# VectorE's side work cut into 64-column pieces, two PSUM banks swapped, and TensorE's matmuls spread over all sixteen steps

## The chip, the cores and the metric

The kernel runs on one core of a Trainium2 chip. The metric is device time in microseconds (us) of one execution. Three runs of the kernel before took 1327.19, 1327.59 and 1330.32 us; the median is 1327.59 us.

## What is computed

The input x has 8 sequences of 512 tokens with 128 features. A recurrent layer with a residual is followed by a gated feed-forward layer with a residual; each layer normalises its input and its output:

```python
x = x + layernorm(recurrent(layernorm(x)))
x = x + layernorm(ffn(layernorm(x)))
```

The recurrent layer projects each token to keys, values, gates (beta), a query and four router logits, and then walks over the 512 tokens. For each of 4 blocks it holds a 32x32 state S:

```python
delta = v_t - einsum('bnij,bnj->bni', S, kn)
S_upd = tanh(beta_t[..., None] * S + delta[..., :, None] * kn[..., None, :])
S = (1 - w) * S + w * S_upd            # w: the router's weight, zero for two of four blocks
Sq = einsum('bnij,bj->bni', S, q_t)    # read out: Sq * Sq * sigmoid(Sq), mixed over blocks, W_out
```

The feed-forward layer is `silu(x@w1) * (x@w2)`, two 512x512 layers with GELU, and a projection back to 128. All is in float32.

## The kernel before

**Tiling.** The 128 partitions hold 8 sequences x 4 blocks x 4 groups of rows; each partition has 8 rows of 32 columns of S. The rows are cut into two parts, h = 0 with 3 rows (96 columns) and h = 1 with 5 rows (160 columns), so that one part computes while the other waits. Tokens are taken in 32 chunks of 16, so a chunk has 8 x 16 = 128 tokens, one for each partition in the token-wise work.

**Turns and steps.** A turn k walks through the 16 tokens of chunk k; `p` (0 to 15) is the step in it. Beside the recurrence, turn k does the token-wise work of other chunks: input normalisation of chunk k+3, projections of chunk k+2, router and keys of chunks k+2 and k+1, the sum over q (`sum_q`) and readout of chunk k-1, output projection of chunk k-1 and its norm (as chunk k-2 in the next turn), feed-forward of chunks k-2, k-3 and k-4. Turns run from -3 to 35; only turns 0 to 31 have a recurrence.

**One step of the recurrence** on VectorE, in program order (line numbers of the kernel before): `product(0)` L753, `add_decayed` of the token before L777, `retrieve(0)` L759, slot 0, `outer_product(0)` L769, `blend(1)` of the token before L787, slot 1, `product(1)` L753, slot 2, `retrieve(1)`, `blend(0)`, `outer_product(1)`. For part 0, TensorE adds beta*S to the outer product (L1058) and ScalarE takes the tanh (`squash`, L576); `blend(0)` waits for that. For part 1, VectorE adds (L777), ScalarE takes the tanh, and `blend(1)` waits. GpSimd makes beta*S (`decay`, L447) and the products with q (`state_q`, L438); ScalarE makes (1-w)*S (`keep`, L571).

**Slots.** `dve_between(p, slot, k)` (L932) puts the token-wise work of VectorE ("glue" below) into slots 0, 1 and 2 of each step, by conditions written by hand. Likewise `act_between`, `pool_between` and `pe_between` put an engine's token-wise work into step p; the tables `SUM_Q_AT`, `H1_AT`, `H2_AT` and `PROJECT_AT` (L1200) say which matmuls of a group run in which step. All engines run in program order and wait on semaphores; SP issues all the DMAs in the order of L385 to L412.

**PSUM.** Bank SQ holds the q sum, the readout's two intermediates, the output projection psY and the feed-forward's result psO. Bank Z holds the input projections, the two transposes and the feed-forward's up projection. Bank F holds gates and hidden layers.

**The lines that the change touches most.** The gate product takes 128 columns in slot 0 of each of steps 2 to 5 (L954: `slot == 0 and p in (2, 3, 4, 5)`); `norm_stats` (L805), `silu` (L826), `key_sums` (L831) and the two parts of `readout` (L791) each take 128 columns in one instruction. `gates` (L1083) issues two of its four matmuls in step 15 and two in step 0 of the next turn, `ups` (L1096) four in step 1, and `sum_q` (L1061) 32 in steps 2 to 7.

Of the kernel before, what the change touches and what calls it, by code (L numbers as in the profile page):

```python
# [10 lines left out]
def sandwich(nc, x, W_inT, W_kqrT, W_vT, W_betaT, b_beta, W_out_rows, w1T, w2T, h1T, h2T, w3T,  # L11
             w1_s, w2_s, h1_s, h2_s, w3_s, ident_in, out):
    B, T, D = x.shape
    P = 128
# [15 lines left out]
    with ExitStack() as ctx:  # L30
# [101 lines left out]
        cst = sb("cst", P, 4, 6)  # L132
# [31 lines left out]
        psY = tile_of(SQ, 0)  # L164
# [137 lines left out]
        def _(sync):  # L302
# [50 lines left out]
            def load_r(c):  # L353
                sync.wait_ge(r_stored, 16 * (c + 1))
                if c >= 2:
                    sync.wait_ge(G_ready[1], (c - 1) * CH)
                    sync.wait_ge(blended[1], (c - 1) * CH + 1)
                    sync.wait_ge(bo_ready, c - 1)
# [26 lines left out]
            for k in TURNS:  # L385
# [30 lines left out]
        def _(pool):  # L416
# [61 lines left out]
            def key_norms(part, c):  # L478
                cols = slice(part * (NB // 2), (part + 1) * (NB // 2))
                if part == 0:  # L480
                    pool.wait_ge(ss_ready, c + 1)
                    if c:
                        pool.wait_ge(rnrm_ready, c)
# [13 lines left out]
            def scale_weights(piece):  # L497
# [15 lines left out]
                else:  # L513
# [5 lines left out]
            SCALE_AT = ((0, 5), (0, 7), (0, 8), (0, 9), (0, 10), (0, 11), (0, 12), (0, 13), (1, 0), (1, 3), (1, 5), (1, 7),  # L519
                        (1, 8), (1, 9), (1, 10), (1, 11), (1, 12), (1, 13), (2, 3), (2, 5))  # L520

            def pool_between(p, k):
# [7 lines left out]
                if real(k + 3) and p == 1:  # L530
                    inv_sqrt(NORM_IN, k + 3)
                if real(k - 3) and p in (3, 5):
                    up_product((p - 3) // 2, k - 3)
                if real(k + 1):
                    if p == 4:
                        keys_normalized(k + 1)
                    if p == 6:
                        refill(k + 1)
                if real(k + 2) and p in (14, 15):
                    key_norms(p - 14, k + 2)  # L540
                if real(k - 4):
# [23 lines left out]
        def _(act):  # L565
# [83 lines left out]
            def sq_tanh_of(c):  # L649
                act.wait_ge(sq_psum, c + 1)  # L650
                if c:
                    act.wait_ge(sq_b_ready, c)
# [12 lines left out]
            def copy_up(c):  # L665
                act.wait_ge(up_psum, c + 1)
                nc.scalar.activation(up[:, :, :].rearrange("p m t -> p (m t)"), PS[:, Z, :], ACT.Copy
# [81 lines left out]
        def _(dve):  # L749
# [551 lines left out]
```

## Time and profile before

| | |
|---|---|
| median of three runs | 1327.59 us |
| profiled execution | 1326.88 us, of which the span from the first to the last instruction is 1325.1 us |
| VectorE (DVE) busy | 1227.8 us, 93% of the span, 5829 instructions |
| GpSimd (POOL) busy | 1004.1 us, 76% |
| TensorE (PE) matmuls busy | 999.4 us, 75% |
| ScalarE (ACT) busy | 848.9 us, 64% |
| mean granted TensorE clock | 0.922 of 2.4 GHz |
| first step's `blend(0)` / last step's `blend(0)` | 27.83 us / 1268.34 us |

How to read it: VectorE's instructions overlap at their ends, so the sum of their durations is more than the time they take up; what one instruction takes up is read from the distance of its start to the start of the next one. A step is the time from one `blend(0)` (S with 96 columns) to the next. The recurrence fills the span from 27.83 us on; before it lie 28 us of start-up and behind it some 57 us in which the last chunks go through readout and feed-forward.

### The profile page before, as it was taken

How to read it: one execution, taken by the hardware profiler on the slowest of the kernel's cores; microseconds unless marked ns; L12 is line 12 of the kernel's file. 1: busy time of each engine (PE TensorE's matmuls, PEld its weight loads, DVE VectorE, ACT ScalarE, POOL GpSimd, SP SyncE). 2: the span in 40 equal slices, each digit the busy share in tenths (PEclk: the TensorE clock that was granted, in tenths of full speed). 3: DMA queues.
4: the chain of work that ended last, by engine and by line, in shares of the span. 5: the costliest groups of instructions: out<-in, count | busy, mean ns of one | idle time of the engine just before them, and what ended most of it. 6: DMA issues, size and time to landing. Idle time of an engine off the chain costs nothing.

```text
span 1325.1 us, 28628 instructions
## 1 busy us (share of the span) xinstructions
PE 999.4 (75%) x6786; PEld 879.4 (66%) x6786; DVE 1227.8 (93%) x5829; ACT 848.9 (64%) x2728; POOL 1004.1 (76%) x2108
## 2 busy tenths in 40 slices
PE   3356677787877778877778877777887877787786
PEld 1245567676766767766667777667776766776686
DVE  4999999999999999999999999999999999999941
ACT  3565666666667666666666666766666676666531
POOL 3788778778887877788787778877777887777742
PEclk9987789989889998889899988989999898999899
DMA  4211111011111111111111111111111111111000
GB/s 121 86 30 29 32 23 31 22 31 33 33 30 29 30 23 31 32 34 26 33 30 23 31 32 34 27 32 28 26 30 32 34 27 30 27 23 31 4 8 7
DMA packets 163130, 41.53 MB, mean 31 GB/s; under 512 B 135313, under 2 KB 152977, under 8 KB 162961
## 3 DMA queue, kind: packets, MB, share of 16 engines
q1 hardware_dynamic: 162960, 39.71, 13.6%
q8 instruction: 54, 0.88, 0.3%
q14 instruction: 116, 0.94, 0.2%
HBM read 28.46 MB, written 9.11 MB: 28 GB/s over the span
## 4 chain that ended last, share of the span: by engine, by line
DVE 66%; issue 16%; PE 10%; ACT 6%; POOL 1%; DMA 1%; SPq 0%; DVEq 0%; POOLq 0%
DVE S L787 22%; DVE Pk L753 18%; DVE PS L769 9%; DVE PS L777 8%; ACT PS L576 5%; PE PS L1058 5%; PE PS L1067 3%; DVE delta L759 3%; DVE cst L807 1%; DVE gate_t L821 1%; DVE shift L815 1%; PE PS L1108 1%; DVE cmv L811 1%; DVE bo L800 0%; DVE PS L794 0%
## 5 line engine op out<-in xcount | busy, mean ns | idle before, releaser
L447 POOL TENSOR_TENSOR bS<-S,vb_ring 128x96 f32<-128x96 f32 (+1 forms) x1024 | 416.0, 406 | 250.3 <-DVE S L787 241.5
L576 ACT ACTIVATE PS<-PS 128x96 f32<-128x96 f32 (+1 forms) x1024 | 267.7, 261 | 342.8 <-PE PS L1058 206.7
L1058 PE MATMUL PS<-bS,ident 128*128 128x96 f32 x1024 | 260.6, 340 | 298.0 <-DVE PS L769 296.3
L571 ACT ACTIVATE G<-S,r_ring 128x96 f32<-128x96 f32 (+1 forms) x1024 | 406.8, 397 | 67.4 <-DVE S L787 11.1
L1058 PEld LDWEIGHTS PS<-bS,ident 128*128 128x128 f32 x1024 | 173.4, 212 | 396.0 <-DVE PS L769 395.8
L438 POOL TENSOR_TENSOR Pq<-S,q_ring 128x256 f32<-128x256 f32 x512 | 376.5, 735 | 1.1 <-DVE S L787 1.1
L787 DVE SCALAR_TENSOR_TENSOR S<-PS,r_ring,G 128x96 f32<-128x96 f32 (+1 forms) x1024 | 351.5, 343 | 15.7 <-ACT PS L576 7.2
L1067 PE MATMUL PS<-Pq,ident 128*128 128x128 f32 x2048 | 297.1, 299 | 2.3 <-ACT yn L586 2.3
L753 DVE TENSOR_TENSOR Pk<-S,PS 128x96 f32<-128x96 f32 (+1 forms) x1024 | 290.2, 283 | 8.6 <-ACT PS L582 2.3
L769 DVE TENSOR_TENSOR PS<-delta,PS 128x96 f32<-128x96 f32 (+1 forms) x1024 | 295.2, 288 | 2.3 <-issue 0.2
L759 DVE TENSOR_REDUCE delta<-Pk 128x3 f32<-128x99 f32 (+1 forms) x1024 | 290.3, 284 | 7.4
L1067 PEld LDWEIGHTS PS<-Pq,ident 128*128 128x128 f32 x2048 | 277.9, 214 | 2.5 <-issue 2.5
L777 DVE TENSOR_TENSOR PS<-PS,bS 128x160 f32<-128x160 f32 x512 | 166.1, 324 | 0.3
L1108 PE MATMUL PS<-u,h 128*128 128x128 f32 x1024 | 137.1, 279 | 5.0 <-POOL u L476 5.0
L1108 PE MATMUL PS<-g,h 128*128 128x128 f32 x1024 | 133.2, 279 | 0.0
L1108 PEld LDWEIGHTS PS<-u,h 128*128 128x128 f32 x1024 | 126.2, 194 | 5.3 <-POOL u L476 5.3
L1108 PEld LDWEIGHTS PS<-g,h 128*128 128x128 f32 x1024 | 123.0, 193 | 2.2
L457 POOL TENSOR_TENSOR crs<-var_eps,minus_half 128x1 f32<-128x1 f32 x128 | 73.2, 572 | 10.7
L1150 PE MATMUL PS<-w_out,bo_own 128*128 128x128 f32 x512 | 77.9, 288 | 0.0
L1150 PEld LDWEIGHTS PS<-w_out,bo_own 128*128 128x128 f32 x512 | 68.2, 201 | 0.0
L1100 PE MATMUL PS<-x1nT,w 128*128 128x128 f32 x256 | 54.5, 383 | 0.0
L453 POOL TENSOR_SCALAR var_eps<-cmv 128x1 f32<-128x1 f32 x128 | 28.1, 219 | 34.3 <-DVE cmv L811 34.3
(97 smaller groups left out, 1048.5 us busy)
## 6 DMA issues: line engine op xcount, KB each, us to landing
q_ring<-q_scratch SPq DMA_DIRECT2D x32, 256.0 KB
kn_ring<-kn_scratch SPq DMA_DIRECT2D x32, 256.0 KB, 2.9
vb_scratch<-vb_st SPq DMA_DIRECT2D x32, 128.0 KB, 4.8
vb_ring<-vb_scratch SPq DMA_DIRECT2D x32, 128.0 KB, 2.1
bo_own<-bo SPq DMA_DIRECT2D x256, 8.0 KB, 1.9
x_in<-x_dram SPq DMA_DIRECT2D x32, 64.0 KB
kn_scratch<-kn_st SPq DMA_DIRECT2D x128, 16.0 KB
out_dram<-o_st SPq DMA_DIRECT2D x32, 64.0 KB
```

Source lines behind the costliest of these rows:

```text
L438: nc.gpsimd.tensor_tensor(Pq[:, c % 2, :, s, :].rearrange("p j i -> p i j"), S[:, g % SR], q_ring[:, c % 2, s].unsqueeze(1).to_broadcast([ ...
L447: nc.gpsimd.tensor_tensor(bS[:, HALF[h]], S[:, (g - 1) % SR, HALF[h]], vb_ring[:, c % 2, 1, HALF[h], s].unsqueeze(2).to_broadcast([P, ROWS ...
L571: nc.scalar.activation(G[:, HALF[h]], S[:, (g - 1) % SR, HALF[h]], ACT.Copy, scale=r_ring[:, c % 2, 1, s:s + 1]).then_inc(G_ready[h], 1)
L576: nc.scalar.activation(U[h], pre[h], ACT.Tanh).then_inc(U_ready[h], 1)
L753: nc.vector.tensor_tensor(Pk[:, c % 2, s, HALF[h], 0:N], S[:, (g - 1) % SR, HALF[h]], kn_bank[c % 2][:, s].unsqueeze(1).to_broadcast([P, R ...
L759: nc.vector.tensor_reduce(delta[:, HALF[h]], Pk[:, c % 2, s, HALF[h]], AX.X, ALU.add, negate=True).then_inc(delta_ready[h], 1)
L769: nc.vector.tensor_tensor(outer[h], delta[:, HALF[h]].unsqueeze(2).to_broadcast([P, ROWS[h], N]), kn_bank[c % 2][:, s].unsqueeze(1).to_bro ...
L777: nc.vector.tensor_tensor(pre[1], outer[1], bS[:, HALF[1]], ALU.add).then_inc(pre_ready[1], 1)
L787: nc.vector.scalar_tensor_tensor(out=S[:, g % SR, HALF[h]], in0=U[h], scalar=r_ring[:, c % 2, 0, s:s + 1], in1=G[:, HALF[h]], op0=ALU.mult ...
L1058: nc.tensor.matmul(PS[:, A, 0:ROWS[0] * N], ident[:, :], bS[:, HALF[0]].rearrange("p i j -> p (i j)"), start=False, stop=True, skip_group_ ...
L1067: last = nc.tensor.matmul(sq_acc, ident[:, :], Pq[:, c % 2, j].rearrange("p t i -> p (t i)"), start=(j == 0), stop=(j == N - 1))
L1108: last = nc.tensor.matmul(tile_of(F, m), w[:, j, m * P:(m + 1) * P], src[:, j], start=(j == 0), stop=(j == MH - 1), skip_group_check=True)
```

## The change

Nothing in what is computed changes. On VectorE each 128-column glue instruction becomes two of 64 columns, and these and the small ones are put into other slots, mostly one in each slot; `norm_stats` writes two sets of statistics (`cst` gets a dimension of 2) that `norm_aggr` joins. On TensorE, psY moves from bank SQ to bank Z and the up projection from Z to SQ; `sum_q` begins in step 0 and ends in step 6; the four gate matmuls run together in step 14 and the four up matmuls in step 15; waits on PSUM banks follow. ScalarE's gate tanh moves from step 1 of turn k (chunk k-3) to step 15 of the turn before, the copy of the up projection from step 3 to step 0, the copy of kn to PSUM (`bank_kn`) from step 15 to step 7. On GpSimd the key norms run in steps 13 and 14 (before 14 and 15), the normalised keys in step 1 (before 4), the input norm's root in step 6 (before 1). SP stores kn ahead of loading vb, and stores r behind loading kn.

```diff
-        psY = tile_of(SQ, 0)
+        psY = tile_of(Z, 0)
...
                     load_q(k + 1)
                     store_vb(k + 1)
+                    store_kn(k + 1)
                     load_vb(k + 1)
+                    load_kn(k + 1)
                     store_r(k + 1)
-                    store_kn(k + 1)
-                    load_kn(k + 1)
...
-            def gate_product(m, c):
-                if m == 0:
+            def gate_product(m, i, c):
+                cols = slice(i * 64, (i + 1) * 64)
+                if m == 0 and i == 0:
                     dve.wait_ge(gate_tanh, c + 1)
-                ins = nc.vector.scalar_tensor_tensor(out=gate_t[:, m], in0=gate_th[:, m], scalar=1.0, in1=tile_of(F, m),
-                                                     op0=ALU.add, op1=ALU.mult)
-                if m % 2 == 1:
+                ins = nc.vector.scalar_tensor_tensor(out=gate_t[:, m, cols], in0=gate_th[:, m, cols], scalar=1.0,
+                                                     in1=tile_of(F, m)[:, cols], op0=ALU.add, op1=ALU.mult)
+                if m % 2 == 1 and i == 1:
                     ins.then_inc(gate_ready[m // 2], 1)
...
+            GATE_AT = ((1, 0), (2, 0), (3, 0), (3, 2), (4, 0), (4, 1), (4, 2), (5, 0))
...
             def sum_q(c, j0, j1):
                 if j0 == 0:
                     pe.wait_ge(q_used, (c + 1) * CH + SR)
-                    if c:
-                        pe.wait_ge(yn_ready, c)
+                    if c >= 2:
+                        pe.wait_ge(up_ready, c - 1)
...
-            def ups(c, m0, m1):
+            def ups(c, k):
                 if c == 0:
                     pe.wait_ge(w2_loaded, 16)
-                for m in range(m0, m1):
-                    last = nc.tensor.matmul(tile_of(Z, m), w2[:, m * P:(m + 1) * P], x1nT[:, :], start=(m == 0), stop=True,
+                if real(k - 4):
+                    pe.wait_ge(on_ready, k - 3)
...
-            SUM_Q_AT = {2: (0, 6), 3: (6, 9), 4: (9, 16), 5: (16, 22), 6: (22, 29), 7: (29, 32)}
+            SUM_Q_AT = {0: (0, 3), 1: (3, 9), 2: (9, 15), 3: (15, 21), 4: (21, 26), 5: (26, 31), 6: (31, 32)}
```

**VectorE, step 4 of a turn in the middle.** `gate_t<-gate_th` is the gate product, `delta<-Pk` is `retrieve`, `PS<-delta,PS` the outer product, `Pk<-S,PS` the product with kn. First the kernel before:

```order
L787 SCALAR_TENSOR_TENSOR S<-PS,r_ring,G 128x96
L769 TENSOR_TENSOR PS<-delta,PS 128x160
L753 TENSOR_TENSOR Pk<-S,PS 128x3x32
L777 TENSOR_TENSOR PS<-PS,bS 128x160
L759 TENSOR_REDUCE delta<-Pk 128x3
L821 SCALAR_TENSOR_TENSOR gate_t<-gate_th,PS 128x128
L769 TENSOR_TENSOR PS<-delta,PS 128x96
L787 SCALAR_TENSOR_TENSOR S<-PS,r_ring,G 128x160
L753 TENSOR_TENSOR Pk<-S,PS 128x5x32
L759 TENSOR_REDUCE delta<-Pk 128x5
```

Then the same step of the changed kernel (its line numbers differ: the gate product is L827):

```order
L787 SCALAR_TENSOR_TENSOR S<-PS,r_ring,G 128x96
L769 TENSOR_TENSOR PS<-delta,PS 128x160
L753 TENSOR_TENSOR Pk<-S,PS 128x3x32
L777 TENSOR_TENSOR PS<-PS,bS 128x160
L759 TENSOR_REDUCE delta<-Pk 128x3
L827 SCALAR_TENSOR_TENSOR gate_t<-gate_th,PS 128x64
L769 TENSOR_TENSOR PS<-delta,PS 128x96
L787 SCALAR_TENSOR_TENSOR S<-PS,r_ring,G 128x160
L827 SCALAR_TENSOR_TENSOR gate_t<-gate_th,PS 128x64
L753 TENSOR_TENSOR Pk<-S,PS 128x5x32
L827 SCALAR_TENSOR_TENSOR gate_t<-gate_th,PS 128x64
L759 TENSOR_REDUCE delta<-Pk 128x5
```

One piece of 128 columns in slot 0 has become three of 64 columns, one in each slot.

**TensorE, from step 14 of a turn to step 1 of the next.** `PS<-bS,ident` opens each step (the addition of beta*S); `w_out,bo_own` is the output projection, `x1nT,w` gates or ups, `Pq,ident` the sum over q; x5 means five matmuls in a row. The kernel before:

```order
L1058 MATMUL PS<-bS,ident 128x96
L1150 MATMUL PS<-w_out,bo_own 128x128 x5
L1058 MATMUL PS<-bS,ident 128x96
L1150 MATMUL PS<-w_out,bo_own 128x128 x2
L1091 MATMUL PS<-x1nT,w 128x128 x2
L1058 MATMUL PS<-bS,ident 128x96
L1091 MATMUL PS<-x1nT,w 128x128 x2
L1058 MATMUL PS<-bS,ident 128x96
L1100 MATMUL PS<-x1nT,w 128x128 x4
```

The changed kernel, where L1106 are the gates and L1118 the ups:

```order
L1074 MATMUL PS<-bS,ident 128x96
L1106 MATMUL PS<-x1nT,w 128x128 x4
L1170 MATMUL PS<-w_out,bo_own 128x128 x3
L1074 MATMUL PS<-bS,ident 128x96
L1170 MATMUL PS<-w_out,bo_own 128x128 x4
L1118 MATMUL PS<-x1nT,w 128x128 x4
L1074 MATMUL PS<-bS,ident 128x96
L1085 MATMUL PS<-Pq,ident 128x128 x3
L1074 MATMUL PS<-bS,ident 128x96
L1085 MATMUL PS<-Pq,ident 128x128 x6
```

Beside the addition, these four steps had 5, 4, 2 and 4 matmuls and have 7, 8, 3 and 6. The smallest numbers of the changed kernel elsewhere are 4 in step 9 and 4 in step 10, which had 6 each.

## Rows read from the trace of the kernel before

**Rows 1.** The page: its span, and the chain that ended last by engine.
```profile
span 1325.1 us, 28628 instructions
DVE 66%; issue 16%; PE 10%; ACT 6%; POOL 1%; DMA 1%; SPq 0%; DVEq 0%; POOLq 0%
```

**Rows 2.** Stretches: 28 turns (4 to 31), then steps 1-3, 6, 7, 10, 14 of turn 10.
```profile
core 0: us, PE busy (x) PEld busy (x) DVE busy (x) ACT busy (x) POOL busy (x), PEclk, DMA share, GB/s
183.92:1268.34 1084.42, 858.45 (x5918) 757.87 (x5917) 1060.43 (x5054) 732.03 (x2361) 859.15 (x1809) 0.93 0.14 29
418.98:421.35 2.37, 0.93 (x7) 0.86 (x6) 2.37 (x13) 1.73 (x6) 2.29 (x7) 0.91 0.04 8
421.35:423.92 2.57, 2.32 (x11) 2.02 (x11) 2.47 (x15) 1.50 (x6) 2.43 (x6) 0.50 0.76 147
423.92:426.51 2.59, 2.40 (x19) 2.21 (x18) 2.59 (x13) 1.90 (x6) 1.78 (x5) 0.92 0.08 15
431.28:433.59 2.31, 2.05 (x18) 1.86 (x17) 2.21 (x10) 1.46 (x6) 2.14 (x5) 1.00 0.18 28
433.59:435.97 2.38, 2.05 (x18) 1.86 (x17) 2.31 (x11) 1.23 (x5) 1.82 (x5) 1.00 0.23 71
440.74:443.18 2.44, 1.86 (x17) 1.67 (x16) 2.44 (x13) 1.66 (x7) 1.45 (x4) 1.00 0.01 3
450.26:452.57 2.31, 1.60 (x14) 1.41 (x13) 2.28 (x12) 1.73 (x6) 1.87 (x5) 1.00 0.00 0
```

**Rows 3.** Timeline of DVE, step 6 of turn 10 (start us, duration us, instruction).
```profile
431.50 0.32 DVE L769 TENSOR_TENSOR PS<-delta,PS 128x160 f32<-128x160 f32 x1
431.73 0.25 DVE L753 TENSOR_TENSOR Pk<-S,PS 128x96 f32<-128x96 f32 x1
431.90 0.32 DVE L777 TENSOR_TENSOR PS<-PS,bS 128x160 f32<-128x160 f32 x1
432.13 0.24 DVE L759 TENSOR_REDUCE delta<-Pk 128x3 f32<-128x99 f32 x1
432.41 0.26 DVE L769 TENSOR_TENSOR PS<-delta,PS 128x96 f32<-128x96 f32 x1
432.58 0.38 DVE L787 SCALAR_TENSOR_TENSOR S<-PS,r_ring,G 128x160 f32<-128x160 f32 x1
432.99 0.32 DVE L753 TENSOR_TENSOR Pk<-S,PS 128x160 f32<-128x160 f32 x1
433.35 0.33 DVE L759 TENSOR_REDUCE delta<-Pk 128x5 f32<-128x165 f32 x1
```

**Rows 4.** Timeline of DVE, slot 0 of step 7 of turn 10.
```profile
434.61 0.28 DVE L828 SCALAR_TENSOR_TENSOR xpT<-sg,PS 128x128 f32<-128x128 f32 x1
434.80 0.25 DVE L769 TENSOR_TENSOR PS<-delta,PS 128x96 f32<-128x96 f32 x1
```

**Rows 5.** Timeline of DVE, slot 1 of step 3 of turn 10.
```profile
425.43 0.38 DVE L787 SCALAR_TENSOR_TENSOR S<-PS,r_ring,G 128x160 f32<-128x160 f32 x1
425.73 0.28 DVE L929 TENSOR_SCALAR r_tok<-uw,lsrec,urec 128x8 f32<-128x8 f32 x1
425.92 0.32 DVE L753 TENSOR_TENSOR Pk<-S,PS 128x160 f32<-128x160 f32 x1
```

**Rows 6.** Timeline of PE: step 2, then step 6 of turn 10.
```profile
422.87 0.74 PE L1058 MATMUL PS<-bS,ident 128*128 128x96 f32 x2 [0.25 <-DVE PS L769]
...
432.73 0.46 PE L1058 MATMUL PS<-bS,ident 128*128 128x96 f32 x2 [0.26 <-DVE PS L769]
433.03 1.75 PE L1067 MATMUL PS<-Pq,ident 128*128 128x128 f32 x14
```

**Rows 7.** Timeline of ACT: part 0's tanh in step 6, second GELU in step 14.
```profile
433.23 0.23 ACT L576 ACTIVATE PS<-PS 128x96 f32<-128x96 f32 x1 [0.45 <-PE PS L1058]
...
451.43 0.59 ACT L672 ACTIVATE g<-PS 128x512 f32<-128x512 f32 x1
```

**Rows 8.** Timeline of PE behind the last step: the sum over q of chunk 31.
```profile
1272.52 7.38 PE L1067 MATMUL PS<-Pq,ident 128*128 128x128 f32 x64 [2.33 <-ACT yn L586]
```

More of the change, by code:

```diff
@@ L704, in act_between @@
                         silu_tanh(k + 2)
+                if real(k + 1) and p == 5:
+                    stage_r(k + 1)
+                if real(k - 1) and p == 8:
+                    sq_tanh_of(k - 1)
+                if real(k + 2):
                     if p == 9:
@@ L935, in dve_between @@
                     c = k - 1
+                    if at == (8, 2):
+                        readout(0, 0, c)
                     if at == (9, 0):
-                        readout(0, c)
+                        readout(0, 1, c)
+                    if at == (9, 1):
+                        readout(1, 0, c)
                     if at == (10, 0):
-                        readout(1, c)
+                        readout(1, 1, c)
                 if real(k - 2):
                     c = k - 2
-                    if at == (0, 0):
-                        norm_stats(NORM_Y, psY, y_psum, c + 1)
-                    if at == (0, 1):
+                    if p == 0 and slot < 2:
+                        norm_stats(NORM_Y, slot, psY, y_psum, c + 1)
+                    if at == (0, 2):
                         norm_aggr(NORM_Y, c)
@@ L947, in dve_between @@
                         norm_shift(NORM_Y, c)
[L948 to L950 removed]
+                    if p == 6 and slot > 0:
+                        norm_stats(NORM_X1, slot - 1, x1[:, c % X1R], x1_ready, c + 1)
+                    if at == (7, 2):
                         norm_aggr(NORM_X1, c)
@@ L973, in dve_between @@
                     c = k + 2
-                    if at == (7, 0):
-                        silu(c)
+                    if p == 7 and slot < 2:
+                        silu(slot, c)
                     if at == (10, 1):
@@ L1219, in pe_between @@
                         transpose_xn(k + 2)
+                if real(k - 1) and p in SUM_Q_AT:
+                    sum_q(k - 1, *SUM_Q_AT[p])
                 if real(k + 2):
@@ L1230, in pe_between @@
                     down(k - 4, k)
+                if real(k - 3) and p in H2_AT:
+                    hidden2(k - 3, *H2_AT[p])
                 if real(k - 2) and p == 12:
                     transpose_x1n(k - 2, k)
-                if real(k - 3) and p in H2_AT:
-                    hidden2(k - 3, *H2_AT[p])
+                if real(k - 2) and p == 14:
+                    gates(k - 2)
                 if real(k - 1) and p in PROJECT_AT:
@@ L1237, in pe_between @@
                 if real(k - 2) and p == 15:
-                    gates(k - 2, 0, 2)
+                    ups(k - 2, k)
             pe.wait_ge(ident_loaded, 16)
```

241 lines of the change are left out of this document (118 added, 123 removed).

## The prediction

> **What bounds the kernel now.** I read the page first, then the stretches by turn and by step, then the timelines of single steps. The page shows VectorE on 66% of the chain that ended last, and no other engine above 10% [rows 1]. So the time is that of VectorE's recurrence, and the question is what one step costs. The 28 turns 4 to 31 take 1084.42 us [rows 2], or 38.73 a turn and 2.42 a step. A step without glue (step 6) takes 2.31. Sixteen of these are 36.96, so a turn holds 1.77 us that glue or another engine adds. That is 49.6 us over 28 turns, and about the most that this change can win in them.
>
> Where do the 1.77 us lie? In the bare step VectorE waits in three places for its own last result [rows 3]. From `retrieve(0)` to the outer product are 0.28 us, from `blend(1)` to `product(1)` 0.41, from `product(1)` to `retrieve(1)` 0.36. An instruction that the next one doesn't wait for is followed sooner: after 0.17 for 96 columns (431.73 to 431.90) and 0.23 for 160 (431.50 to 431.73); after `blend(1)`, 0.30 [rows 5]. So the gaps are empty for 0.28 - 0.17 = 0.11 in slot 0, 0.41 - 0.30 = 0.11 in slot 1, 0.36 - 0.23 = 0.13 in slot 2. A glue piece that fits costs nothing.
>
> A piece of 128 columns takes up 0.19 [rows 4] and makes its step 2.38 instead of 2.31 [rows 2]: 0.07 too long. There are twelve in a turn (statistics of four norms, four gate products, silu, key sums, two parts of the readout): 0.84. The second readout part, whose output is transposed, costs more: its step, the tenth, is 2.44, so 0.06 above the 0.07. Step 3 has two pieces in slot 0 and the weights in slot 1, which take up 0.19 [rows 5] against the 0.11 that are free: some 0.13 and 0.08 more. Together 1.11. The other 0.66 goes to TensorE's clock: in step 1 TensorE is busy for 0.93 of 2.37 us, the granted clock falls to 0.50 (1.2 GHz) for all of step 2 and is back at 0.92 in step 3 [rows 2]. There the addition takes 0.74 instead of 0.46 [rows 6], the tanh comes late, and steps 2 and 3 grow to 2.57 and 2.59.
>
> **The pieces.** Twelve pieces become 24 of 64 columns. The trace before shows none of 64. Between the starts behind 96 and behind 160 columns lie 0.06 us for 64 columns, so 64 take up 0.17 - 0.03 = 0.14, and from the 128-column row 0.19 - 0.06 = 0.13. I take 0.13. That is 0.02 over in slots 0 and 1 and nothing over in slot 2, 0.015 on average: 24 x 0.015 = 0.36 a turn. Bounds: nothing (all fit), or 0.17 as for 96 columns, 0.05 over, 1.2 a turn.
>
> What stays of the small glue: the weights, 0.08; half of the readout's surcharge on each of two pieces, 0.06; step 14 now has two small reductions in slot 0 and step 12 two comparisons in slot 1, for which I take the 0.19 of [rows 5] for a pair, 0.08 each: 0.16. Other slots get one small piece each, at nothing. Sum 0.36 + 0.08 + 0.06 + 0.16 = 0.66 a turn against 1.11.
>
> The Trainium skill, "VectorE: DVE Perf Modes", in the section on the TRN2 errata, gives each VectorE instruction a fixed part of 58 cycles with SBUF operands and 120 with PSUM, plus a cycle for each column at 0.96 GHz, and advises large tiles because small ones pay it again each time. By that rule a 64-column piece takes 0.127 us from SBUF, as I have it, but 0.192 from PSUM, and splitting is bad for all that read PSUM. The row speaks against the second: the silu, which reads PSUM, takes up 0.19 with 128 columns, not 0.258. What the rule would give is the fourth rival.
>
> **TensorE.** An addition starts 0.30 before the next matmul can (432.73 to 433.03), and at full clock a pass takes 2.05 / 18 = 0.114 in step 6 [rows 2]; a float32 matmul is two passes. The fullest steps of the changed kernel are 14 (7 matmuls: 0.30 + 14 x 0.114 = 1.90) and 15 (8 matmuls: 0.30 + 16 x 0.114 = 2.12); both are below 2.31. In step 14 the gates first need the bank that the second GELU reads. It starts 1.17 us into its step (451.43 against the step's 450.26 [rows 2, 7]) and takes 0.59, to 1.76; the addition starts at 1.45 (432.73 against 431.28) and the gates could at 1.75. With the time that a semaphore takes they wait some 0.1, 2.00 in all, still inside. In step 0 the sum over q must wait for GpSimd's product of the last token, but there it has only 3 matmuls. I cost these waits at nothing; if TensorE's next addition does slip behind its work, it costs what it slips less the 0.13 by which the tanh is early (433.46 against the blend at 433.59 [rows 2, 7]). No stretch of the new order is as thin as the one ahead of the fall: steps 0 and 1 go from 2 and 4 matmuls to 3 and 6, and steps 9 and 10, now the thinnest, keep 4 and 4. So I let the clock stay at 2.4 GHz in these 28 turns, and the 0.66 go. Bounds: all of it goes, or as much comes back elsewhere (third rival).
>
> Gain a turn: 1.77 - 0.66 = 1.11; times 28 is 31.1 us.
>
> **The other engines.** GpSimd works 859 us in these turns, 30.7 of 38.7 a turn; in 37.6 it still has 18% left. ScalarE has 26.1. The moved ScalarE pieces (gate in step 15, copy of the ups in step 0, kn in step 7) are no longer than the GELU of 0.59, which sits in the same place of step 14 now, so I cost them at nothing. The copy of the ups stands ahead of the tanh of step 0, though, and waits for the last matmul of step 15: this is the tightest place (second rival). On SP the four stores of kn now go ahead of the load of vb, and r goes behind kn's load; kn is read eight steps earlier. Ahead of step 7, SP has some 16 us for the work of a few issues, so nothing is late in the steady turns.
>
> **Start, first turns, end.** In the start ScalarE now waits for the first kn before it stages chunk 1, work that VectorE has ahead of the first product; kn's store also goes earlier. I take +0.4 us (0 to 2). In turns 0 to 2 TensorE has few other matmuls; the fuller steps can only cost there (full steps 14 and 15 of turn 2 come behind thin ones), the pieces gain a bit: 0 (-2 to +3). Turn 3 is an ordinary one: -0.6. Behind the last step, the sum over q no longer waits the 2.33 us for yn [rows 8], but still for GpSimd's last product, so I take 1.5 of it as gained; the output projection now stands behind the gates there. I take -1 (-2 to +1).
>
> **Sum.** -31.1 + 0.4 + 0 - 0.6 - 1 = -32.3. Against the profiled execution (1326.88: span 1325.1 and 1.8 around it) that is 1294.6; the median of the runs is 0.7 above this execution, so 1295.
>
> **Rivals.**
> 1. The gaps take the pieces whole. A dependent start may leave more room than the differences say. Then 0.36 falls away: another 10 us, 1285. For it: small glue in slots 1 and 2 cost nothing in steps of 2.31. Against: the 128-column piece cost its 0.07 as computed.
> 2. TensorE and ScalarE get in each other's way from step 14 to step 1: gates wait for the GELU, ups end late, their copy stands ahead of the tanh, the sum waits for GpSimd. Each is within 0.1 to 0.3 of its limit by the sums above. At 0.3 to 0.7 a turn it takes 8 to 20 us: 1303 to 1315.
> 3. Slower: the clock falls all the same, at steps 9 and 10 (4 and 4 matmuls) or in step 0, and the step behind has 6 matmuls. At 1.2 GHz a pass takes 2.32 / 11 = 0.21 [rows 2], so such a step needs 0.74 - 0.16 + 12 x 0.21 = 3.1 (the 0.16 of overlap as at full clock), 0.8 over, and the next one is late too. At two such steps, 1.3 to 1.6 a turn, more than the 1.11 won: 28 x 0.2 to 0.5 on top, 1332 to 1340. It decides from about 1.1 us a turn on. For it: in step 0, TensorE idles until GpSimd's product is there. Against: the fall in the trace came behind 0.93 of 2.37 busy; thin steps here have about 0.46 + 8 x 0.114 = 1.4.
> 4. Pieces that read PSUM are dearer, or splitting doesn't pay: 18 of the 24 read PSUM. If the fixed part is most of such a piece and 64 columns take up the 0.19 of 128 [rows 4], 0.06 more than I take, they cost 1.1 more a turn, and the gain is gone with it: 1326, no change. Against it stands the 0.06 that 64 columns make between [rows 3]'s starts. The page named above speaks for it.
>
> **How the numbers follow.** The forecast gets 60%, its own range 1288 to 1302. Rival 1 has 10%, rival 2 15%, rival 3 10%, rival 4 5%. A measurement of this kernel tells about 0.3%, 4 us, from no change. Forecast, rivals 1 and 2 are faster: 0.85; rival 4 is the same: 0.05; rival 3 is slower: 0.10. The range from 1282 to 1317 holds the first three and leaves out rivals 3, 4 and the tails.
>
> **What would show it.** Right: steps between 2.31 and 2.35 where one 64-column piece stands in each slot; step 3 near 2.41; additions at 0.46 in all steps of turns 4 to 31, the granted clock near 1.00 there; a turn near 37.6. Wrong: starts 0.17 or more behind a 64-column piece (rival 4 or the upper bound); an addition that starts well over 1.5 us into steps 15, 0 or 1 with TensorE busy ahead of it, or a tanh behind the copy of the ups (rival 2); additions of 0.74 in any step of the middle turns (rival 3).

## The result

The changed kernel takes 1297.57 us (median of 4 runs, 1295.44 to 1298.65), the kernel before beside it 1328.86 us (4 runs, 1327.19 to 1330.32). The ratio is 0.9765, its 95% interval 0.9751 to 0.9778. The forecast was 1295 us.

The profile of the changed kernel, first the page's span and its chain that ended last by engine (before: [rows 1]):

```profile
span 1293.6 us, 28983 instructions
DVE 70%; issue 15%; ACT 7%; PE 4%; SPq 2%; POOL 1%; DMA 1%; DVEq 0%; POOLq 0%; ACTq 0%
```

VectorE's share of the chain has grown, TensorE's has fallen from 10% to 4%, that of its additions (L1058 before, L1074 now) from 5% to 2%. Next the stretches, with the columns of [rows 2]: the 28 turns, then steps 1, 2, 3, 6, 7, 10 and 14 of turn 10.

```profile
185.38:1236.83 1051.45, 809.22 (x5918) 704.16 (x5917) 1045.44 (x5381) 732.93 (x2362) 858.34 (x1807) 1.00 0.14 29
412.90:415.21 2.31, 1.66 (x13) 1.61 (x14) 2.31 (x13) 1.53 (x6) 2.20 (x6) 1.00 0.31 67
415.21:417.61 2.40, 1.91 (x17) 1.72 (x16) 2.40 (x13) 1.68 (x6) 1.91 (x5) 1.00 0.78 154
417.61:420.09 2.48, 1.92 (x17) 1.73 (x17) 2.48 (x13) 1.71 (x6) 1.86 (x5) 1.00 0.16 20
424.74:427.05 2.31, 1.82 (x16) 1.63 (x15) 2.31 (x13) 1.41 (x6) 2.13 (x5) 1.00 0.03 3
427.05:429.37 2.32, 1.83 (x14) 1.52 (x13) 2.32 (x13) 1.74 (x6) 2.23 (x6) 1.00 0.00 0
434.01:436.35 2.34, 1.49 (x13) 1.30 (x12) 2.34 (x14) 1.67 (x7) 1.46 (x4) 1.00 0.00 0
443.57:445.89 2.32, 1.82 (x14) 1.50 (x13) 2.32 (x14) 1.73 (x6) 2.12 (x5) 1.00 0.00 0
```

The 28 turns lost 1084.42 - 1051.45 = 33.0 us; a turn takes 37.55 us instead of 38.73. In step 2 the granted clock is 1.00 where it was 0.50. Averaged over turns 4 to 30, the sixteen steps (from one `blend(0)` to the next, in us) are:

| step | 0 | 1 | 2 | 3 | 4 | 5 | 6 | 7 | 8 | 9 | 10 | 11 | 12 | 13 | 14 | 15 |
|---|---|---|---|---|---|---|---|---|---|---|---|---|---|---|---|---|
| before | 2.39 | 2.50 | 2.58 | 2.77 | 2.44 | 2.38 | 2.32 | 2.38 | 2.38 | 2.40 | 2.48 | 2.39 | 2.31 | 2.37 | 2.32 | 2.31 |
| after | 2.41 | 2.33 | 2.40 | 2.40 | 2.34 | 2.32 | 2.33 | 2.33 | 2.34 | 2.32 | 2.34 | 2.34 | 2.37 | 2.33 | 2.34 | 2.33 |

In steps 1 to 3 before, 56 of the 81 additions took over 0.55 us (41 of them about 0.74); after, one of all 432 did. The addition of step 2 of turn 10, which took 0.74 before [rows 6]:

```profile
416.66 0.46 PE L1074 MATMUL PS<-bS,ident 128*128 128x96 f32 x2 [0.49 <-DVE PS L769]
```

And a 64-column piece takes up what was forecast. Slot 0 of step 1, VectorE's timeline (start, duration), which answers to [rows 4]:

```profile
413.91 0.21 DVE L827 SCALAR_TENSOR_TENSOR gate_t<-gate_th,PS 128x64 f32<-128x64 f32 x1
414.04 0.25 DVE L769 TENSOR_TENSOR PS<-delta,PS 128x96 f32<-128x96 f32 x1
```

From start to start 0.13 us, where the 128-column piece had 0.19. All 216 gate pieces of turns 4 to 30 take up 0.13.

### The profile page after: what moved, and what is told of

Same layout as the page of the kernel before. It is cut to its first block, busy times and chain, and to the rows that moved or that the text cites. A ratio compares the mean times of both kernels' runs of the same rounds, so it can differ in the third digit from the quotient of the medians.

```text
span 1293.6 us, 28983 instructions
## 1 busy us (share of the span) xinstructions
PE 953.9 (74%) x6786; PEld 828.7 (64%) x6786; DVE 1214.0 (94%) x6213; ACT 849.6 (66%) x2728; POOL 1004.8 (78%) x2108
## 4 chain that ended last, share of the span: by engine, by line
DVE 70%; issue 15%; ACT 7%; PE 4%; SPq 2%; POOL 1%; DMA 1%; DVEq 0%; POOLq 0%; ACTq 0%
DVE S L787 22%; DVE Pk L753 17%; DVE PS L777 9%; DVE PS L769 6%; ACT PS L575 6%; DVE delta L759 5%; DVE cst L812 2%; DVE gate_t L827 2%; PE PS L1074 2%; PE PS L1125 1%; DVE bo L804 1%; SPq L316 1%; DVE shift L820 1%; DVE cmv L816 1%; SPq L395 1%
## 5 line engine op out<-in xcount | busy, mean ns | idle before, releaser
L1074 PE MATMUL PS<-bS,ident 128*128 128x96 f32 x1024 | 246.6, 324 | 277.1 <-DVE PS L769 272.6
L1074 PEld LDWEIGHTS PS<-bS,ident 128*128 128x128 f32 x1024 | 160.8, 198 | 373.1 <-DVE PS L769 371.6
L1085 PE MATMUL PS<-Pq,ident 128*128 128x128 f32 x2048 | 275.8, 281 | 33.6 <-POOL Pq L438 33.6
L753 DVE TENSOR_TENSOR Pk<-S,PS 128x96 f32<-128x96 f32 (+1 forms) x1024 | 286.0, 279 | 2.1
L759 DVE TENSOR_REDUCE delta<-Pk 128x3 f32<-128x99 f32 (+1 forms) x1024 | 286.0, 279 | 1.3
L1085 PEld LDWEIGHTS PS<-Pq,ident 128*128 128x128 f32 x2048 | 251.5, 195 | 39.3 <-POOL Pq L438 39.0
L1125 PE MATMUL PS<-g,h 128*128 128x128 f32 x1024 | 137.3, 284 | 0.0
L1170 PE MATMUL PS<-w_out,bo_own 128*128 128x128 f32 x512 | 76.6, 284 | 0.0
L1170 PEld LDWEIGHTS PS<-w_out,bo_own 128*128 128x128 f32 x512 | 67.7, 199 | 0.0
L827 DVE SCALAR_TENSOR_TENSOR gate_t<-gate_th,PS 128x64 f32<-128x64 f32 x256 | 51.1, 206 | 4.5 <-ACT gate_th L661 4.5
```

Source lines behind the costliest of these rows:

```text
L753: nc.vector.tensor_tensor(Pk[:, c % 2, s, HALF[h], 0:N], S[:, (g - 1) % SR, HALF[h]], kn_bank[c % 2][:, s].unsqueeze(1).to_broadcast([P, R ...
L759: nc.vector.tensor_reduce(delta[:, HALF[h]], Pk[:, c % 2, s, HALF[h]], AX.X, ALU.add, negate=True).then_inc(delta_ready[h], 1)
L1074: nc.tensor.matmul(PS[:, A, 0:ROWS[0] * N], ident[:, :], bS[:, HALF[0]].rearrange("p i j -> p (i j)"), start=False, stop=True, skip_group_ ...
L1085: last = nc.tensor.matmul(sq_acc, ident[:, :], Pq[:, c % 2, j].rearrange("p t i -> p (t i)"), start=(j == 0), stop=(j == N - 1))
L1125: last = nc.tensor.matmul(tile_of(F, m), w[:, j, m * P:(m + 1) * P], src[:, j], start=(j == 0), stop=(j == MH - 1), skip_group_check=True)
```

## The experiments

"Slow" additions are those over 0.55 us. The last two columns are of the one profiled execution of each kernel; that of e2 took 1332.72 us, 2.4 above its median, that of e3 1311.18, 3.9 below. All nine kernels beside the two of the case:

| kernel | median us | ratio to before, 95% | mean of turns 4 to 31 | turns (of 4 to 30) with a slow addition |
|---|---|---|---|---|
| before | 1328.86 | 1 | 38.73 | 27 |
| after | 1297.57 | 0.9765 (0.9751 to 0.9778) | 37.55 | 1 |
| e1, before with idle matmuls | 1318.93 | 0.9929 (0.9910 to 0.9948) | 38.20 | 0 |
| e2, after with whole pieces | 1330.37 | 1.0010 (1.0000 to 1.0021) | 38.71 | 11 |
| e3, after with thin steps 0 and 1 | 1315.11 | 0.9896 (0.9868 to 0.9923) | 38.14 | 27 |
| e4, e3 with idle matmuls | 1293.25 | 0.9739 (0.9718 to 0.9760) | 37.54 | 0 |
| e5, two places mended | 1298.30 | 0.9766 (0.9740 to 0.9792) | 37.57 | 6 |
| e5w, e2 with idle matmuls | 1325.94 | 0.9976 (0.9957 to 0.9995) | 38.52 | 2 |
| e6, e5 with the ends mended | 1289.14 | 0.9703 (0.9678 to 0.9729) | 37.59 | 4 |
| e7, as e5w in step 9 alone | 1323.50 | 0.9951 (0.9937 to 0.9966) | 38.42 | 3 |
| e8, the best | 1282.83 | 0.9646 (0.9619 to 0.9672) | 37.47 | 1 |

### The clock alone: e1 and e4

e1 puts nine idle matmuls a turn into the kernel before, which write PSUM that nothing reads at that time:

```diff
                         gates(k - 3, 2, MH)
+                        filler(4)
                     if p == 1:
+                        filler(2)
                         ups(k - 3, 0, MH)
...
                     gates(k - 2, 0, 2)
+                    filler(3)
```

> The kernel before, with 9 idle matmuls more in a turn (3 in step 15, 4 in step 0, 2 in step 1, results never read), so that TensorE is no longer thin there. Theory (gaps and clock): the clock's fall costs 0.66 us a turn, so without it a turn takes 38.1, additions take 0.46 in every step, and the time falls by 28 x 0.66 = 18 us, to 1309. Rival (pieces alone: the fall is a side effect and the glue is what costs): no change, 1327, or slower by the added matmuls.

Steps 1 to 3 of turn 10 of e1:

```profile
417.68:420.06 2.38, 1.83 (x16) 1.64 (x15) 2.38 (x13) 1.73 (x6) 2.30 (x7) 1.00 0.03 9
420.06:422.45 2.39, 1.83 (x16) 1.64 (x15) 2.39 (x15) 1.60 (x6) 2.25 (x6) 1.00 0.79 154
422.45:425.03 2.58, 1.89 (x17) 1.70 (x15) 2.58 (x14) 1.80 (x6) 1.93 (x5) 1.00 0.09 19
```

TensorE has 1.83 us of work in step 1 instead of 0.93 and the clock stays at 1.00. No addition is slow, and a turn takes 38.20: the fall cost 38.73 - 38.20 = 0.53 us a turn. Step 3 at full clock still takes 2.58, with VectorE busy throughout. So what is left above 16 bare steps (36.96) is 1.24 us, which I put down to glue. The time, 1318.93, missed the expected 1309: the 28 turns won 14.8 us and not 18, turns 0 to 3 lost 2.1, and the stretch behind the last step grew from 56.7 to 61.0; there, too, the idle matmuls stand between gates and ups. So the clock's price is read from the turns, and the whole time understates it.

e3 takes the changed kernel and puts the sum over q and the first hidden layer back into steps 2 to 10; gates and ups stay in steps 14 and 15, so that steps 0 and 1 have no matmuls of their own but the addition. e4 fills these two steps with 4 and 6 idle matmuls. The edit of e3:

```diff
-            SUM_Q_AT = {0: (0, 3), 1: (3, 9), 2: (9, 15), 3: (15, 21), 4: (21, 26), 5: (26, 31), 6: (31, 32)}
-            H1_AT = {6: (0, 5), 7: (5, 9), 8: (9, 14), 9: (14, 16)}
+            SUM_Q_AT = {2: (0, 6), 3: (6, 12), 4: (12, 16), 5: (16, 22), 6: (22, 29), 7: (29, 32)}
+            H1_AT = {7: (0, 3), 8: (3, 10), 9: (10, 14), 10: (14, 16)}
```

> The changed kernel with the sum over q in steps 2 to 7 and the first hidden layer in steps 7 to 10 as in the kernel before, so that TensorE has nothing but the addition in steps 0 and 1. Theory: the clock falls to 0.5 around steps 1 and 2 and additions take 0.74 there; 0.4 to 0.7 us a turn come back, 1309 to 1317. Rival (the place of the matmuls makes no difference to the clock as long as their number is the same): 1298.

> The kernel of the thin steps 0 and 1, with 4 and 6 idle matmuls put into them (results never read). Theory (clock): the clock stays up, and the time is that of the changed kernel within some 3 us, 1295 to 1301. Rival (order: a sum that starts late makes later stages late, whatever the clock): as slow as without the idle matmuls, 1309 or more.

Steps 1 to 3 of turn 10, of e3 and then of e4:

```profile
414.71:417.03 2.32, 0.46 (x2) 0.30 (x2) 2.32 (x14) 1.53 (x6) 2.21 (x6) 1.00 0.29 71
417.03:419.43 2.40, 0.95 (x5) 0.95 (x6) 2.40 (x14) 1.61 (x6) 1.89 (x5) 0.86 0.76 145
419.43:422.31 2.88, 2.88 (x16) 2.88 (x15) 2.55 (x14) 1.51 (x6) 2.27 (x5) 0.53 0.20 30
```

```profile
411.28:413.60 2.32, 1.72 (x15) 1.53 (x14) 2.32 (x14) 1.53 (x6) 2.22 (x6) 1.00 0.25 72
413.60:416.00 2.40, 1.91 (x17) 1.72 (x16) 2.40 (x14) 1.68 (x6) 1.91 (x5) 1.00 0.81 148
416.00:418.48 2.48, 1.91 (x17) 1.72 (x17) 2.48 (x13) 1.71 (x6) 1.87 (x5) 1.00 0.18 29
```

With 0.46 us of work in step 1 the clock falls in step 2 and comes back only behind step 3, which has 2.88 us of work at the low clock. Idle matmuls in these steps bring the turn to 37.54, that of the changed kernel. It is TensorE's activity in steps 0 and 1 that keeps the clock there, not which work it does, and it is worth 38.14 - 37.54 = 0.60 us a turn in these two executions; as e3's was 3.9 us below its median, it is rather more. e3 came out as expected, e4 1.8 us below its expected range.

### The pieces alone: e2, e5w and e7

e2 gives the changed kernel its 128-column pieces back, each in the first of its two slots (shown for the gate product, the others likewise):

```diff
-                cols = slice(i * 64, (i + 1) * 64)
+                if i == 1:
+                    return
+                cols = slice(0, P)
                 if m == 0 and i == 0:
```

> The changed kernel with the twelve pieces whole again, each at the place of its first half (128 columns; the second half's place stays empty); TensorE, ScalarE and GpSimd as changed. Theory: a 128-column piece overfills its gap by 0.07, two halves by 0.03, the readout's second part by some 0.06 more, so 0.45 to 0.5 us a turn come back: 1297.6 + 13 to 16 = 1311 to 1313, clock still at 1.00 in the middle turns. Rival (clock alone): no change, 1298. Rival (each instruction's fixed part counts): faster than 1298.

e2 is as slow as the kernel before; both the expected 1311 to 1313 and the clock at 1.00 were missed. The 16 turns without a slow addition take 38.18 us, 0.65 above the 37.53 of the changed kernel's such turns, and the difference lies in the steps that hold a whole piece; the other 11 take 39.44. So the longer pieces alone are a good half of what the 28 turns lost (28 x 0.65 = 18 us), and the rest, 28 x (38.71 - 38.18) = 15 us, goes with the slow additions, now mostly at steps 11 and 12. Turns 0 to 3 of this execution lost 3.7 us besides, and it is 2.4 above the median, so the split of the median time is not known to the microsecond. The 38.18 are 1.22 above 16 bare steps, as e1's 1.24: with whole pieces the new slots win next to nothing on balance, so it is the cutting that pays. Steps 9 to 12 of turn 4, then of turn 5:

```profile
210.97:213.37 2.40, 1.61 (x13) 1.38 (x13) 2.37 (x12) 1.65 (x7) 2.22 (x6) 1.00 0.02 7
213.37:215.69 2.32, 1.43 (x12) 1.24 (x12) 2.29 (x13) 1.59 (x7) 1.38 (x4) 1.00 0.07 8
215.69:218.07 2.38, 1.37 (x12) 1.18 (x11) 2.35 (x13) 1.72 (x6) 1.46 (x4) 1.00 0.13 13
218.07:220.41 2.34, 1.94 (x18) 1.75 (x17) 2.34 (x15) 1.84 (x7) 2.24 (x6) 1.00 0.17 25
```

```profile
249.08:251.47 2.39, 1.56 (x13) 1.33 (x12) 2.36 (x12) 1.59 (x7) 2.17 (x6) 1.00 0.01 3
251.47:253.78 2.31, 1.42 (x10) 1.23 (x10) 2.28 (x12) 1.58 (x7) 1.38 (x4) 0.90 0.07 8
253.78:256.77 2.99, 2.37 (x12) 2.07 (x11) 2.53 (x13) 1.64 (x6) 1.65 (x4) 0.50 0.13 13
256.77:259.75 2.98, 2.98 (x16) 2.98 (x16) 2.43 (x13) 1.81 (x7) 2.65 (x6) 0.50 0.12 22
```

The same work, and in one turn the clock holds while in the next it falls late in step 10. Were the long steps the cause of the slow additions, or the other way round? e5w adds three idle matmuls in step 9 and three in step 10:

```diff
+                    filler(psV, 3)
                 nc.tensor.matmul(psV, w_v[:, :], xpT[:, :], start=True, stop=True, skip_group_check=True)
...
+                    filler(psO, 3)
                 for m in range(MH):
                     last = nc.tensor.matmul(psO, g2[:, m], w3[:, m], start=(m == 0), stop=(m == MH - 1))
```

> The changed kernel with pieces of 128 columns (as in the run with whole pieces), and beside it idle matmuls of 128 columns, three in step 9 and three in step 10 of each turn, into PSUM tiles that are written in full afterwards. Theory: the whole pieces cost 0.49 us a turn by themselves, and the rest of what that run lost (1330 against 1298) is TensorE's clock, which falls behind the thin steps 9 and 10. With these filled no addition of steps 10 to 13 takes 0.74 us, a turn takes 38.04 us, and the time is 1311 to 1314. Rival: the long steps 10 to 12 come from the readout's whole pieces themselves (a transposed output, waited for by TensorE), and the slow additions follow from them; then steps 10 to 12 stay long, the time stays at 1325 to 1331.

The slow additions of steps 10 to 13 are gone, as the clock theory has it; the time is nearly what the rival said, but for another reason. VectorE's timeline in slot 0 of step 11 of turn 10 shows it; what stands in brackets is the wait and who ended it:

```profile
447.25 0.25 DVE L759 TENSOR_REDUCE delta<-Pk 128x3 f32<-128x99 f32 x1
447.69 0.30 DVE L814 BATCH_NORM_STATS2 cst<-PS 128x6 f32<-128x128 f32 x1 [0.19 <-PE PS L1170]
```

The statistics wait for the down projection (L1170), which the idle matmuls of step 10 put off. That makes step 11 2.67 or more in every turn. e7 leaves these three out and has six in step 9 instead:

> Whole pieces of 128 columns again, with six idle matmuls of 128 columns in step 9 of each turn, ahead of the projection of v and beta, and none in step 10. In the run with fillers in steps 9 and 10 no addition of steps 10 to 13 was slow, but step 11 took 2.68 us in every turn, since the three idle matmuls of step 10 put off the down projection, for whose result the statistics in slot 0 of step 11 wait. Theory (clock): without these three, step 11 goes back to 2.39, the additions stay at 0.46, a turn takes 38.2 us and the time is 1314 to 1318. Rival: what keeps the clock up is TensorE's work in step 10; then a third of the turns has additions of 0.74 in steps 10 to 12 again, a turn takes some 38.6 and the time is 1326 to 1331.

Step 11 went back to 2.41 and slow additions stayed away from steps 10 to 12 in turns 4 to 29. The time, 1323.50, missed the expected 1314 to 1318. The six matmuls put off the addition of step 10, which rose from the 2.32 of e2's fast steps to 2.39 in most turns (2 us), one step 10 took 3.89 (1.5 us), and the first turns got no better. The 24 turns without a slow addition take 38.31, with those 0.07 removed 38.24, near e2's 38.18. So the split of e2's loss stands, but idle matmuls are not free.

### The two places that were not forecast: e5

Steps 0 and 2 of the changed kernel (2.41 and 2.40) are 0.10 and 0.09 over a bare step. e5 mends what the trace showed there:

```diff
-                if part == 1:
+
+            def key_eps(c):
                     pool.wait_ge(nrm_ready, 2 * (c + 1))
...
-                    if p == 2:
+                    if p == 4:
                         residual(k - 2)
...
-                    if p == 1:
+                    if p == 2:
                         keys_normalized(k + 1)
...
                     if at == (2, 1):
-                        chosen_reciprocal(c)
-                    if at == (2, 2):
                         soft(c)
+                    if at == (2, 2):
+                        key_scales(c)
+                        chosen_reciprocal(c)
```

> The changed kernel, with two places of its steady turn mended. (1) GpSimd: the small add that puts epsilon to the key norms stays in step 15, as the last of its glue there, while the normalised keys move from step 1 to step 2 and the residual add from step 2 to step 4, so that GpSimd reaches the product with q and beta*S of step 0 on time. (2) VectorE: `soft` moves from slot 2 of step 2, where GpSimd's 160-column beta*S runs beside it, to slot 1, and the reciprocal of the chosen weights and the key scales from slots 1 of step 2 and 2 of step 15 to slot 2 of step 2. Theory: step 0 of the changed kernel (2.41 us) is long because GpSimd is late, and step 2 (2.40) because `soft` takes up 0.21 us in that slot. Then step 0 falls to 2.34 and step 2 to 2.34, a turn by 0.13 to 37.42, the time by some 4 us to 1294. Rival for step 0: the copy of the ups, ahead of the tanh on ScalarE, makes it long; then step 0 stays at 2.40. Rival for step 2: any TENSOR_SCALAR or small piece costs as much in any of the slots; then step 2 stays at 2.40 and the time within 2 us of the changed kernel's.

GpSimd around step 0 of turn 10, of the changed kernel (the step begins at 410.49), then of e5 (at 413.09):

```profile
410.56 0.74 POOL L438 TENSOR_TENSOR Pq<-S,q_ring 128x256 f32<-128x256 f32 x1
411.25 0.36 POOL L447 TENSOR_TENSOR bS<-S,vb_ring 128x96 f32<-128x96 f32 x1
```

```profile
412.96 0.74 POOL L438 TENSOR_TENSOR Pq<-S,q_ring 128x256 f32<-128x256 f32 x1
413.65 0.36 POOL L447 TENSOR_TENSOR bS<-S,vb_ring 128x96 f32<-128x96 f32 x1
```

In the changed kernel the product with q starts 0.07 behind the step's begin, in e5 0.13 ahead of it. beta*S for the addition is then ready at 0.92 instead of 1.12, and step 0 falls to 2.34. The copy of the ups stands ahead of the tanh in both, so it was not what made the step long.

At the same time e5 takes GpSimd's residual add out of step 2, so the step's time alone would not tell the two apart; the rows of `soft` do. `soft` in step 2 of turn 10, the changed kernel's slot 2, then e5's slot 1:

```profile
417.17 0.30 DVE L923 TENSOR_SCALAR r_tok<-lexp,lsrec 128x4 f32<-128x4 f32 x1
417.38 0.31 DVE L759 TENSOR_REDUCE delta<-Pk 128x5 f32<-128x165 f32 x1
```

```profile
419.33 0.22 DVE L926 TENSOR_SCALAR r_tok<-lexp,lsrec 128x4 f32<-128x4 f32 x1
419.46 0.31 DVE L756 TENSOR_TENSOR Pk<-S,PS 128x160 f32<-128x160 f32 x1
```

It takes up 0.21 in the one and 0.13 in the other, in nearly every turn, and step 2 falls to 2.33. Both mended places gave what was expected, 0.14 us a turn. The time did not move: steps 11 and 12 gave it back. Steps 10 to 12 of turn 9 of e5:

```profile
398.45:400.79 2.34, 1.49 (x13) 1.29 (x12) 2.34 (x14) 1.66 (x7) 1.45 (x4) 1.00 0.00 0
400.79:403.29 2.50, 1.57 (x10) 1.38 (x9) 2.40 (x14) 1.65 (x6) 1.65 (x4) 0.77 0.12 16
403.29:406.13 2.84, 2.84 (x17) 2.84 (x17) 2.43 (x13) 1.81 (x7) 2.57 (x6) 0.60 0.12 15
```

In 6 of 27 turns the clock falls in step 11; such turns take 38.04, the other 21 take 37.42. Turns 0 to 3 also took 2.3 us more (159.75 us from the first `blend(0)` on, against 157.47 of the changed kernel), 0.7 of it in step 7 of turn 0, where ScalarE waits for kn.

### The ends, and the best version: e6 and e8

e6 adds idle matmuls in turns -1 to 2, and copies the kn of chunks 0 and 1 in step 15 again:

```diff
-                    if p == 7:
+                    if p == (15 if k <= 0 else 7):
                         bank_kn(k + 1)
...
+                if k in FILL and p in FILL[k]:
+                    filler(FILL[k][p])
```

> The kernel with GpSimd's and `soft`'s places mended, and beside it three things at the ends: idle matmuls into bank F in step 15 of turn -1 and in turns 0 to 2, where TensorE has little of its own; kn of chunks 0 and 1 copied to PSUM in step 15 as before the change, not in step 7; the count of the router's comparisons in a slot of its own in step 10. Theory: turns 0 to 2, which take 38.3, 40.1 and 40.8 us in the changed kernel, are long because the clock is low where TensorE has little to do and because step 7 of turn 0 waits for kn; with the filler each takes 37.4 to 37.8, so that 6 to 8 us go in the first turns, about 1.4 in the other turns by the count, and the time is 1284 to 1288. Rival: the first turns are long because of the transfers that come in beside them (weights and inputs) or because of work ahead of the tanh on ScalarE; then they stay above 39 and the time is 1292 to 1294.

Turns 0 to 3 take 150.26 us instead of 157.47, and the first `blend(0)` comes at 25.86 instead of 27.91. Of the 7.2 us, step 7 of turn 0 gives 0.9 (2.32 instead of 3.23), as kn's copy no longer stands in it; the rest came with the idle matmuls. The time, 1289.14, missed the expected 1284 to 1288: turns 1 and 2 take 38.3 and 38.6 instead of 37.4 to 37.8, and the count won nothing. ScalarE's copy of kn in the start, of the kernel before, of the changed one, and of e6:

```profile
25.20 0.60 ACT L582 ACTIVATE PS<-kn_ring 128x512 f32<-128x512 f32 x1 [2.80 <-DMA kn_ring<-kn_scratch]
```

```profile
21.31 0.60 ACT L581 ACTIVATE PS<-kn_ring 128x512 f32<-128x512 f32 x1 [3.25 <-DMA kn_ring<-kn_scratch]
21.85 0.29 ACT L604 ACTIVATE kq_st<-PS 128x164 f32<-128x164 f32 x1
```

```profile
21.57 0.60 ACT L584 ACTIVATE PS<-kn_ring 128x512 f32<-128x512 f32 x1
```

The change brings kn 3.9 us earlier, but ScalarE waits 3.25 us for it with chunk 1's keys queued behind. e6 keeps the first and drops the second. In e6 the count of comparisons, moved to step 10, made that step 2.43, and 4 turns still had a slow addition in step 11.

e8 puts the count back, moves GpSimd's scaling of weights off step 15 of turn 0 and step 0 of turn 1, drops the idle matmuls in step 0 of turns 1 and 2, and puts four idle matmuls into step 9 of turns 3 to 29:

```diff
+                if 3 <= c - 2:
+                    filler(4, psV)
                 nc.tensor.matmul(psV, w_v[:, :], xpT[:, :], start=True, stop=True, skip_group_check=True)
```

> The best kernel so far (GpSimd's and `soft`'s places mended, idle matmuls in the first turns) with four edits: the comparison count back in step 12 beside its pair; four idle matmuls in step 9 of turns 3 to 29, ahead of the projection of v and beta; GpSimd's scaling of weights out of step 15 of turn 0 and step 0 of turn 1; no idle matmuls in step 0 of turns 1 and 2. Theory: the mended places won 0.14 us a turn in steps 0 and 2, and lost as much in steps 11 and 12, where the clock fell in 4 to 6 turns of 27; with TensorE filled in step 9 no addition is slow, a turn takes 37.39 us (the sum of the steps with fast additions) against 37.56, 4.5 us less over 27 turns, and steps 0, 1 and 12 of turns 1 to 3 come down by some 2 us: 1282 to 1285. Rival: the falls at step 11 have another cause than the thin steps 9 and 10 (they come with the start of the second hidden layer); then they stay in 4 to 6 turns and the time is 1287 to 1289.

It takes 1282.83 us, faster than the changed kernel (ratios 0.9646 and 0.9765 to the kernel before). Of turns 4 to 30 only turn 30 has slow additions, and in that one neither the projection of v and beta nor the idle matmuls stand in step 9. Steps 9 to 11 of turn 9, then of turn 30:

```profile
383.22:385.54 2.32, 1.60 (x13) 1.37 (x12) 2.32 (x13) 1.63 (x7) 2.21 (x6) 1.00 0.00 0
385.54:387.88 2.34, 2.34 (x21) 2.18 (x20) 2.34 (x13) 1.66 (x7) 1.45 (x4) 1.00 0.00 0
387.88:390.20 2.32, 1.39 (x11) 1.13 (x10) 2.32 (x13) 1.75 (x6) 1.47 (x4) 1.00 0.11 11
```

```profile
1168.63:1170.95 2.32, 1.60 (x13) 1.29 (x11) 2.32 (x13) 1.22 (x5) 2.23 (x6) 1.00 0.00 0
1170.95:1173.48 2.53, 1.12 (x6) 1.05 (x6) 2.36 (x11) 1.13 (x5) 1.64 (x4) 0.78 0.03 6
1173.48:1176.51 3.03, 2.54 (x12) 2.25 (x12) 2.51 (x13) 1.78 (x6) 1.53 (x4) 0.50 0.10 10
```

## Why the prediction was right, and where it was not

The direction, its two causes and the size were right; several terms were not. That the span lost 31.5 us where 32.3 were forecast is luck in part: the 28 turns won 1.9 us more than forecast (33.0 against 31.1), and start, first turns and end together lost 1.5 where they were to win 1.2.

- **The pieces.** A 64-column piece was to take up 0.13 and be 0.015 over on average. It takes up 0.13, and step 4 with three of them is 0.03 over a bare step. The gate product above reads PSUM and takes up 0.13 all the same. The TRN2 errata section of the Trainium skill's "VectorE: DVE Perf Modes", by which splitting is bad, gave the fourth rival, with 0.192 estimated from that page for such a piece; the measurement decides against it here.
- **The split of the 1.77 us.** 1.11 were put down to glue and 0.66 to the clock. e1 shows 1.24 and 0.53. So the pieces won 1.24 - 0.59 = 0.65 a turn where 0.45 was forecast, and the clock 0.53 where 0.66 was; the two errors offset each other, which is luck. One of them is a reading of turn 10 alone: the prediction's glue for step 3 (0.07 + 0.13 + 0.08) already fills its 2.59, which it laid to the clock as well. e1's 2.58 at full clock says glue; on average step 3 took 2.77, and the 0.19 above e1's are the clock's.
- **What stays of the glue.** 0.66 were forecast, 37.55 - 36.96 = 0.59 are there. The pair in step 14 costs 0.03 and the pair in step 12 0.04 (in the turns without a slow addition), not 0.08 each, and the pieces less than 0.36. Against that stand two costs that the sum had at nothing. "GpSimd still has 18% left" is a mean over the turn: in step 15 the key norms and the small add behind them made it 0.2 late, and step 0 paid 0.07 (e5). "Other slots get one small piece each, at nothing" failed for `soft`: 0.07 in step 2.
- **The clock in the 28 turns.** It stays up nearly everywhere, as forecast; in turns 29 and 31 the addition of step 11 is slow, the prediction's own sign of the third rival. The 10% for that rival were read off too few rows: steps 9 and 10 are near enough to a fall that in the profiled executions of e2 (0.65 us more a turn) and e5 (0.14 less) the clock falls behind them in 11 and 6 of 27 turns, and in e8 four idle matmuls in step 9 end it. e2's price of such a turn, 39.44 - 38.18 = 1.26, is near the 1.3 to 1.6 named there.
- **The start.** +0.4 was forecast and +0.1 measured (27.91 against 27.83), the sum of kn's earlier landing and ScalarE's wait for it.
- **The first turns.** Turns 0 to 3 were to win 0.6 and lost 1.4 (157.47 against 156.09). Step 7 of turn 0 takes 3.23, where ScalarE waits 1.18 for kn: "nothing is late in the steady turns" was true of the steady turns alone. And step 15 of turn 2 takes 3.41 (before 2.56): its addition starts 2.5 us into it, behind the matmuls of a now full step 14 at the low clock. The prediction named that danger and gave it nothing.
- **The end.** -1 was forecast, 0 came: from the last `blend(0)` to the span's end are 56.8 us, before 56.7. TensorE's timeline behind the last step, in part:

```profile
1239.35 7.41 PE L1085 MATMUL PS<-Pq,ident 128*128 128x128 f32 x64 [1.11 <-POOL Pq L438]
...
1255.75 1.13 PE L1106 MATMUL PS<-x1nT,w 128*128 128x128 f32 x8 [0.56 <-ACT g L671]
1256.71 1.73 PE L1170 MATMUL PS<-w_out,bo_own 128*128 128x128 f32 x14
```

The sum over q starts 2.52 us behind the last `blend(0)` and not 4.18 as before [rows 8], so 1.7 are won, as the 1.5 of the prediction. But the output projection, in front of the gates before, now stands behind them, and these wait for the second GELU. So the statistics of the output projection's result (L812, before L807) start 21.65 us behind the last `blend(0)`, where they started 21.60 behind it before. The term named this and was too small.

The terms by measurement: -33.0, +0.1, +1.4 and 0, together -31.5, which is the difference of the two spans.

## To carry to other kernels

Read a gap that a piece is to fill from the starts of its neighbours in one step, and cut the piece to that gap; here twelve pieces cut in two were worth 0.65 us a turn although nothing less was computed. Before a gain is put down to the clock, fill the idle engine with matmuls into free PSUM: that prices the fall in one run, and where steps are near the edge it is a cheap safeguard, if the idle work stands where nothing waits behind it. An engine's share of free time says nothing about the one step in which its pieces meet; count its work step by step ahead of the instruction that the recurrence needs.

## What the hardware showed

The clock does not fall or hold by the program alone: with the same matmuls in steps 9 and 10, turn 4 of e2 stayed at full clock and turn 5 fell to 1.2 GHz. e5, which only took 0.14 us out of a turn, had six such falls where the changed kernel had one. These are counts of one execution each, and the changed kernel's other three had mean granted clocks of 0.970 to 0.974 against 0.975 of the profiled one and 0.969 of e5's, so that the 0.14 us made the difference is not shown.

`soft`, on 4 columns, takes up 0.21 us in all 27 turns (4 to 30) of the changed kernel, where GpSimd is busy beside it from its start to its end (with the 160-column beta*S, then the product with q). It takes up 0.13 in the kernel before, where GpSimd is idle beside it in 26 of 27 turns, and in 26 turns of e5, where GpSimd's 160-column product begins 0.17 behind `soft`'s start. The Trainium skill, "GPSIMD Engine Reference", section "Specifications", says that GpSimd's access to SBUF is shared with VectorE and that VectorE's two-port modes and instructions with two SBUF inputs contend with it. The rows above would fit that, but no row shows in which mode `soft` runs, and other small pieces cost no more beside the same 160-column product (`lsrec` takes up 0.07). Which of `soft`'s features makes the difference stays open.
